# Rotary attention stage rebuilt: token-major projections, and the second feed-forward tiles planned inside the stage

## Chip, cores and metric

The kernel runs on the eight cores of one Trainium2 chip. Each core runs the same program on its own data: four cores share one batch, and each of them ends with 512 of its 2048 tokens. The metric is the device time of the slowest core in microseconds, smaller is better.

## What is computed

Four blocks, each added to the running x (2 batches of 2048 tokens, 256 columns):

```
x = x + attn_a(layernorm(x))    # 8 heads of 128, 2 KV heads, latent 32 per KV head, causal
x = x + ffn(layernorm(x))       # FP4 blocks of 16 quantized and restored for x, hidden and weights; silu(gate) * up
x = x + attn_b(layernorm(x))    # 16 heads of 16, one shared key/value head, rotary on q and k, biases, causal
x = x + ffn(layernorm(x))       # the same weights again
```

In attn_b, q = x Wq + bq (256 columns), k and v = x Wk + bk, x Wv + bv (16 columns each); rotary turns the first 8 of each 16 columns by the token's angle: x * cos + rot(x) * sin. Scores are scaled by 1/4, masked, softmaxed; the output goes through Wo, plus bo.

## The kernel before

Four stages follow one another, with a barrier between them (nc.Block): `attend` for the latent attention (0 to about 430 us of the span), `feed_forward` "first" over 16 token tiles (about 433 to 578), `attend` for the rotary attention, and `feed_forward` "second" over the core's own 4 tiles. Only the last two change.

**The rotary stage** works in 4 chunks of 512 tokens (`CHUNKS`, `CH`). Every core projects keys and values for all 2048 tokens, and queries for its own 128 of each chunk. A unit u is one chunk's queries: 16 heads x 128 = 2048 score rows, against the keys of chunks 0 to u. Two passes over the scores are made.

- *Pieces*, the pass for the row maxima: one 128 x 512 matmul (`piece`, L750-L760) into one of four PSUM slots, and one VectorE reduction of it (`read`, L1087-L1097: L1091 plain, L1096 with the causal mask). Unit u has 16 (u + 1) pieces, 160 in all. Then `finish` (L1099-L1116) takes the maxima of a unit, TensorE turns them (L766), VectorE splits them into two bf16 parts, and two DMAs (L652) put them below the stacked queries.
- *Scores, exp, values*: for each key tile n of the unit, a step is four score matmuls ("banks" of four heads, L802; on the diagonal with a mask matmul, L806) through three PSUM score banks, four Exp activations on ScalarE (L895), and four value matmuls that share the array, one head quarter each (L821). 4 steps in unit 0, up to 16 in unit 3.

The bf16 products keep float32 accuracy by splitting q and k into three bf16 parts and stacking six pairs of parts over 96 partitions.

**Projections before** (feature-major): VectorE norms and normalizes x (`norm` L992, `normalize` L1008, line L1015), TensorE turns it (L709), ScalarE copies it out (L877). `query` (L712, L726) makes q and its rotated twin with features on partitions; VectorE applies bias and cos/sin (L1043); GpSimd splits it in five operations (L925-L929). `key` (L739) makes 16 rows x 512 tokens; VectorE does the rotary sum and the split in seven operations on only 16 partitions (L1064-L1075). `value` (L747) has a product of its own. `stack(c)` on SyncE moves the parts into the stacks: 3 DMAs of q to DRAM (L627), 6 of k (L630), 6 of q back (L633), per chunk.

**Division**: after unit u, ScalarE keeps the output (`keep`, L859), 4 DMAs gather the row sums, VectorE inverts them, one DMA to DRAM and four back spread the inverses, and GpSimd divides (L957; for the last unit L1270, in the second feed-forward).

**Order**: `plan` (L123) writes one static order of operations that all engines follow. It goes through the score steps; after each operation `work` lets `take` (L196) insert projections or pieces whose modelled due time has come (slack 250 ns). It reads all of a unit's pieces before its scores begin (`read_until`, L222).

**The second feed-forward** begins when the rotary stage is over: for each of four tiles the output projection (L1337), add and layernorm statistics, quantization of 256 columns in eight VectorE steps (L487-L495, L1459), turn (L1309), split into high and low, 18 gate/up matmuls (L1318, L1323) into three PSUM banks of its own, Silu (L1371), two copies (L1372, L1380), product (L1447), quantization of 704 columns, turn, 6 down matmuls (L1355: two instructions each), add (L1420), store. Its loop overlaps neighbouring tiles.

## Time and profile before

| what | us |
|---|---|
| median of 3 runs (lowest, highest) | 857.26 (849.6, 862.67) |
| the profiled execution | 849.31 |
| span of its slowest core, core 0 | 847.5 |
| spans of the other cores | 835.9 to 842.0 |
| rotary stage, core 0 | 578.7 to 781.7 |
| second feed-forward, core 0 | 781.7 to 847.5 |

The profiled execution is one run: its 849.31 us are the span and 1.8 us around it. Stage borders are read off the timeline (first norm of the rotary stage, last `keep`). Busy times of an engine over a stretch say how full it was, not what it waited for; TensorE's busy time also contains the pipeline latency of short matmuls.

### The profile page before, as it was taken

The numbers are of one execution on the slowest core, as the hardware profiler recorded it, in microseconds if no ns is written. First come the engines' busy times: TensorE is split into PE (matmuls) and PEld (weight loads), VectorE is DVE, ScalarE is ACT, GpSimd is POOL, SyncE is SP. The second block draws the span as 40 slices with busy tenths as digits, with TensorE's granted clock in tenths as the row PEclk, the third lists the DMA queues.
The fourth block names the chain that finished last, engine by engine and source line by source line (L and its number), as shares of the span: only waits on it lengthen the run. The fifth ranks groups of instructions, "written<-read, shape, count | busy, mean of one in ns | idle before, by whom it ended". The sixth has DMA issues, their size and how long they took to land. (4 is left out here: it accounts for less than half of the span.)

```text
span 847.5 us, 11216 instructions; the slowest of 8 cores (835.9 to 847.5 us)
## 1 busy us (share of the span) xinstructions
PE 729.1 (86%) x3794; PEld 389.7 (46%) x3794; DVE 628.8 (74%) x1366; ACT 307.3 (36%) x622; POOL 304.4 (36%) x227
## 2 busy tenths in 40 slices
PE   0898999999999999789679999886867899988776
PEld 0544444444444443233467777664632222222564
DVE  0684677878788889956589999984887999800594
ACT  0102225445455456545222322220102245586121
POOL 0420016456536467000287888851330000010241
PEclk9988769999999999989899999996966799999788
DMA  8360004004000000000120000000221000010000
GB/s 248 112 153 2 2 2 108 15 15 107 2 1 14 1 15 1 1 14 1 47 113 2 1 1 0 1 1 1 53 59 22 2 14 15 1 39 1 13 7 19
DMA packets 33255, 25.89 MB, mean 31 GB/s; under 512 B 18992, under 2 KB 27568, under 8 KB 32944
## 3 DMA queue, kind: packets, MB, share of 16 engines
q1 hardware_dynamic: 32432, 23.60, 10.3%
...
## 5 line engine op out<-in xcount | busy, mean ns | idle before, releaser
L895 ACT ACTIVATE latent_probs<-latent_ps_scores 128x512 f32<-128x512 f32 (+3 forms) x320 | 152.8, 539 | 174.7 <-PE latent_ps_scores L806 69.2
L951 POOL TENSOR_TENSOR latent_probs<-latent_probs 128x2048 f32<-128x2048 f32 (+2 forms) x30 | 111.1, 3703 | 145.5 <-ACT latent_probs L895 145.4
L1091 DVE TENSOR_REDUCE latent_piece_max<-latent_ps_slot 128x1 f32<-128x512 f32 x192 | 120.9, 682 | 20.9 <-PE latent_ps_slot L758 20.3
L758 PE MATMUL latent_ps_slot<-latent_k_stack,latent_q_stack 96*128 96x512 f32 (+3 forms) x320 | 120.3, 434 | 2.1 <-DVE latent_piece_max L1096 0.8
L802 PE MATMUL latent_ps_scores<-latent_q_stack,latent_k_stack 98*128 98x512 f32 (+3 forms) x320 | 118.2, 419 | 4.4 <-DMA latent_q_stack<-latent_max_part 3.2
L895 ACT ACTIVATE rotary_probs<-rotary_ps_scores 128x512 f32<-128x512 f32 (+3 forms) x160 | 78.0, 537 | 84.4 <-PE rotary_ps_scores L806 61.1
L758 PEld LDWEIGHTS latent_ps_slot<-latent_k_stack,latent_q_stack 96*128 96x128 f32 x320 | 58.9, 202 | 73.7 <-issue 70.6
L802 PEld LDWEIGHTS latent_ps_scores<-latent_q_stack,latent_k_stack 98*128 98x128 f32 x320 | 62.5, 200 | 46.4 <-ACT latent_probs L895 33.7
L1096 DVE CUSTOM_DVE_ANT_0 latent_ps_slot<-latent_ps_slot,future_q 128x128 f32<-128x128 f32 (+3 forms) x128 | 60.1, 514 | 26.5 <-PE latent_ps_slot L758 26.5
L821 PE MATMUL latent_ps_out<-latent_probs,latent_v_tiles 128*32 128x512 f32 (+3 forms) x640 | 76.5, 551 | 0.2
L758 PE MATMUL rotary_ps_slot<-rotary_k_stack,rotary_q_stack 96*128 96x512 bf16 x160 | 62.1, 425 | 10.7 <-DVE rotary_v_tiles L1083 6.5
L1091 DVE TENSOR_REDUCE rotary_piece_max<-rotary_ps_slot 128x1 f32<-128x512 f32 x96 | 58.1, 673 | 4.5 <-PE rotary_ps_slot L758 4.3
L802 PE MATMUL rotary_ps_scores<-rotary_q_stack,rotary_k_stack 98*128 98x512 bf16 (+3 forms) x160 | 51.9, 359 | 7.7 <-ACT rotary_probs L895 4.0
L839 PE MATMUL latent_ps_sums<-latent_probs,ones 128*32 128x512 f32 (+3 forms) x400 | 50.5, 579 | 0.7 <-ACT latent_sums L866 0.7
L1355 PE MATMUL first_f_ps_down<-w_down_T,first_f_hidden_T 128*128 128x256 f32 x192 | 47.4, 398 | 4.2 <-ACT first_f_hidden_T L1377 4.2
L1283 POOL TENSOR_TENSOR first_f_source<-first_f_gate,first_f_up 128x320 f32<-128x320 f32 (+1 forms) x32 | 44.5, 1404 | 11.5 <-ACT first_f_up L1372 11.2
L957 POOL TENSOR_TENSOR rotary_out<-rotary_out,rotary_inverse 128x512 f32<-128x512 f32 x3 | 3.8, 1268 | 121.8 <-DMA rotary_inverse<-rotary_inverse 121.8
L758 PEld LDWEIGHTS rotary_ps_slot<-rotary_k_stack,rotary_q_stack 96*128 96x128 bf16 x160 | 15.1, 102 | 64.4 <-issue 62.9
L1318 PE MATMUL first_f_ps_gate_up<-w_gate_up_T_high,first_f_x_high 128*128 128x512 f32 (+1 forms) x96 | 42.0, 437 | 1.4 <-ACT first_f_x_high L1366 1.4
L1355 PEld LDWEIGHTS first_f_ps_down<-w_down_T,first_f_hidden_T 128*128 128x128 f32 x192 | 36.3, 196 | 13.8 <-ACT first_f_hidden_T L1377 9.2
L1096 DVE CUSTOM_DVE_ANT_0 rotary_ps_slot<-rotary_ps_slot,future_own 128x512 f32<-128x512 f32 x64 | 41.7, 722 | 0.1
L821 PE MATMUL rotary_ps_out<-rotary_probs,rotary_v_tiles 128*32 128x512 f32 (+3 forms) x320 | 37.6, 542 | 0.6 <-ACT rotary_probs L895 0.4
...
## 6 DMA issues: line engine op xcount, KB each, us to landing
...
raw_gu<-in_w_gu SPq DMA_DIRECT2D x1, 1408.0 KB, 12.5
...
```

Of the source, the lines that this page charges most:

```text
L758: last = nc.tensor.matmul(out[:, 0:w], stacks.q[0:MROW, u % att.ring, row * P:(row + 1) * P], stacks.k[0:MROW, g % att.kv_groups, c * CH:c ...
L802: last = nc.tensor.matmul(out[:, :, off:], stacks.k[:, g % att.kv_groups, n * P:(n + 1) * P], att.heads_of(stacks.q[:, u % att.ring, bank ...
L821: last = nc.tensor.matmul(att.heads_of(ps_o[32 * h:32 * h + 32, :], off), stacks.v[:, n, vg:vg + 32], att.heads_of(probs[:, s % att.probs_ ...
L839: last = nc.tensor.matmul(ps_n[32 * h:32 * h + 32, off:CH], kept["ones"][:], probs[:, step_number[u, first] % att.probs_slots, h, off:CH], ...
L895: nc.scalar.activation(att.heads_of(probs[:, s % att.probs_slots, bank], off), att.heads_of(ps_s[number % SCORE_BANKS][:], off), ACT.Exp, ...
L951: nc.gpsimd.tensor_tensor(both, both, more, ALU.add).then_inc(pair_added, 1)
L957: nc.gpsimd.tensor_tensor(o_t[:, u], o_t[:, u], inverse[u % 2][:], ALU.mult).then_inc(divided, 1)
L1091: nc.vector.reduce_max(piece_max[:, u, row, c:c + 1], scored, AX_X).then_inc(slot_read, 1)
L1096: nc.vector.tensor_tensor_reduce(out=scored, in0=scored, in1=future[:, CH - w:CH], scale=1.0, scalar=3 * NEG, op0=ALU.add, op1=ALU.max, ac ...
L1283: nc.gpsimd.tensor_tensor(source[:, D + lo:D + hi], gate[b][:, lo:hi], up[b][:, lo:hi], ALU.mult).then_inc(hidden_ready, 1)
L1318: nc.tensor.matmul(ps_gu[:, span], x_high[b][:, c, :], w[:, c, span], start=c == 0 and w is w_high, stop=False)
L1355: last = nc.tensor.matmul(ps_y[:, 0:D], hidden_t[b][:, c, :], w_down[:, c, :], start=c == 0, stop=c == HB - 1)
```

## The change

The second call of `attend` and the second `feed_forward` go away; one function `attend_own` does both in one block, in an order that a new planner `plan_own` lays out.

- *Projections* become token-major (tokens on partitions). ScalarE normalizes. `query` is one bias matmul (K = 1) and 8 matmuls of 32 x 512 outputs in four column groups; `key` is one bias matmul and 8 matmuls of 48 columns that give k, rotated k and v together. VectorE multiplies by cos or sin (2 operations for q, 3 for k and v, all on 128 partitions). GpSimd and ScalarE alternate in the split (3 + 2 operations for q, 3 + 3 for k). TensorE turns the parts (16 + 4 bf16 matmuls per chunk) straight into PSUM slots, and ScalarE (VectorE for banks 1 and 3 of the first chunk) copies them into the stacks. No DMA is left on this path; cos and sin are loaded as 32 rows, turned once by 16 matmuls, and 4 DMAs make the own tokens' table.
- *Scores* go in pairs of steps: bank 0 of both, bank 1 of both, ...; values once per pair.
- *Second feed-forward*: tile t follows `divide(t)` at once, inside the stage. Its products use the four shared PSUM slots. Up is no longer copied out: VectorE multiplies the gate with up from PSUM. One buffer of each kind instead of two. All eight quantization steps are on VectorE, both scalings on GpSimd.
- *Order*: `Plan.run` is a list scheduler over job streams with assumed times. It always takes the job that can begin first; among jobs that could begin together the lower rank goes first.

Cut to its core:

```diff
+PLACES = (0, 1, 2, 3)
-ROTARY = Attention("rotary", 16, 16, BF16, 3, [...], 1, 16, 0.25, OWN, 4, 4, CHUNKS, 250.0)
+ROTARY = Attention("rotary", 16, 16, BF16, 3, [...], 1, 16, 0.25, OWN, 4, 4, CHUNKS, 250.0, PLACES, 1.5, {})
...
+    def run(self, urgency, tiled=(), switch=90, stall=80):
+                begins = max(at, free[engine])
+                rank = urgency[name]
+                if engine == "PE" and mode and key[0] in tiled:
+                    rank = -1
+                found = (begins, rank, at, name, where)
...
+def plan_own(att):
+    def project(c):
+        p.job("project", "PE", ("query", c), 2600, [("from", "turn_x", c, DC - 1)], holds=True)
+        p.job("rope", "DVE", ("from", "query", c), 700, [("query", c), ("own_tables",)] + earlier("last_q", c - 2), frees=("query", c))
+        p.job("project", "PE", ("key", c), 2000, [("from", "turn_x", c, DC - 1)], holds=True)
...
+        for piece in att.pieces(u):
+            p.job("piece", "PE", piece, max(110, w * 0.425), stacks, holds=True)
+            p.job("read", "DVE", ("from", *piece), 80 + 1.03 * w + 110 * masked, [piece], frees=piece)
...
+    urgency.update({"own": 0.5, "own_bo": 0.5, "project": 1, "from_x": 1, "rope": 1, "parts_ACT": 0.9, "parts_POOL": 0.9,
+                    "into_PE": 0.8, "into_ACT": 0.8, "into_DVE": 0.8})
+    urgency.update({"piece": 3, "read": 2, "values": 4, "scores": 5, "exp": 2})
+    urgency.update(att.ranks)
+    urgency.update({f"tile{t}_{engine}": att.tile_urgency + t / 10 for t in range(len(units)) for engine in ("PE", "DVE", "ACT", "POOL", "SP")})
...
+def tile(p, stream, t):
+    job("PE", ("proj", t), 1750, [("divide", t)], holds=True)
...
+    for s in range(3):
+        job("PE", ("products", t, s), 1450 if s < 2 else 1100, [("from", "turn_xq", t)], holds=True)
+    job("ACT", ("from", "products", t, 0), 3400, [("products", t, 1)] + taken("products", 2), frees=("products", t, 0))
+    job("DVE", ("from", "products", t, 1), 400, [("from", "products", t, 0)] + earlier("quant_h", 7), frees=("products", t, 1))
+    job("DVE", ("from", "products", t, 2), 460, [("products", t, 2), ("from", "products", t, 0)], frees=("products", t, 2))
...
-            attend(nc, kept, ROTARY, None, weights, stacks, probs, out_b)
-        feed_forward(nc, "second", kept, kept["x_own"], OWN // P, own_out, GH, weights,
-                     Last(ROTARY, out_b, lambda h: out_b[32 * h + 16:32 * h + 17, len(ROTARY.units) - 1]), y_out)
+            attend_own(nc, kept, ROTARY, weights, stacks, probs, out_a, out_b, y_out)
...
+                def query(op):
+                    nc.tensor.matmul(out[:], weights.one[:], weights.bq[:], start=True, stop=False)
+                    for k in range(DC):
+                        for t in range(tiles):
+                            own_rows = slice(t * OWN_TILE, (t + 1) * OWN_TILE)
+                            last = nc.tensor.matmul(out[own_rows, :], xn_t[:, k, t * P:t * P + OWN_TILE], weights.wq[:, k, :],
+                                                    start=False, stop=k == DC - 1)
...
+                def turn_q(op):
+                    pe.wait_ge(q_step[c], 5)
+                    for h in range(att.bank_heads):
+                        last = nc.tensor.matmul(out[0:MROW, h * P:(h + 1) * P], q_parts[c % 2][:, bank * att.bank_heads + h].rearrange("p j d -> p (j d)"),
+                                                ident16[:], start=True, stop=True)
...
+                    elif kind == "products":
+                        nc.scalar.activation(gate[:, 0:CH], src[:], ACT.Silu).then_inc(slot_taken, 1)
+                        wait_filled(act, ("products", t, 1))
+                        nc.scalar.activation(gate[:, CH:HID], slot(("products", t, 1))[:, 0:HID - CH], ACT.Silu).then_inc(gate_kept, 1)
```

## Rows read from the trace of the kernel before

**Rows 1.** Stretches of the last two stages: length, busy of each engine, PEclk, DMA.

```profile
core 0: us, PE busy (x) PEld busy (x) DVE busy (x) ACT busy (x) POOL busy (x), PEclk, DMA share, GB/s
578.70:615.70 37.00, 26.65 (x140) 19.57 (x141) 27.97 (x83) 4.76 (x9) 11.41 (x17) 0.81 0.15 35
615.70:639.80 24.10, 14.99 (x52) 7.45 (x52) 20.80 (x51) 1.19 (x1) 5.35 (x8) 0.64 0.26 60
639.80:743.00 103.20, 92.84 (x479) 26.57 (x480) 92.25 (x205) 47.75 (x97) 2.53 (x2) 0.90 0.04 8
743.00:781.70 38.70, 33.57 (x219) 8.59 (x218) 0.25 (x1) 31.90 (x67) 3.64 (x2) 1.00 0.08 19
781.70:794.00 12.30, 8.17 (x26) 5.46 (x26) 6.51 (x22) 0.53 (x2) 3.44 (x6) 0.80 0.09 24
794.00:847.50 53.50, 40.49 (x158) 31.66 (x158) 36.58 (x64) 11.30 (x20) 13.78 (x11) 0.82 0.03 10
```

**Rows 2.** Timeline of the projections and unit 0: start, length, engine, line.

```profile
586.11 2.05 PE L726 MATMUL rotary_ps_slot<-rotary_xn_T,rotary_wq 128*128 128x128 f32 x8 [0.78 <-ACT rotary_xn_T L877]
...
589.90 0.61 DVE L1043 SCALAR_TENSOR_TENSOR rotary_q_cos<-rotary_ps_slot,rotary_bq,rotary_cos 128x128 f32<-128x128 f32 x2 [2.15 <-PE rotary_ps_slot L726]
...
591.17 0.73 POOL L925 TENSOR_TENSOR rotary_q_cos<-rotary_q_cos,rotary_q_sin 128x256 f32<-128x256 f32 x1 [4.84 <-DVE rotary_q_sin L1043]
...
615.73 0.59 PE L758 MATMUL rotary_ps_slot<-rotary_k_stack,rotary_q_stack 96*128 96x512 bf16 x1 [0.77 <-DVE rotary_k_sin L1065]
...
639.61 0.18 DVE L1107 TENSOR_REDUCE rotary_row_max<-rotary_piece_max 128x16 f32<-128x16 f32 x1
...
643.44 0.61 PE L802 MATMUL rotary_ps_scores<-rotary_q_stack,rotary_k_stack 98*128 98x512 bf16 x1 [2.99 <-DMA rotary_q_stack<-rotary_max_part]
```

**Rows 3.** VectorE's groups by line in the rotary stage: count, busy us, mean ns.

```profile
L1091 DVE TENSOR_REDUCE rotary_piece_max<-rotary_ps_slot 128x1 f32<-128x512 f32 x96 | 58.1, 673 | 4.5 <-PE rotary_ps_slot L758 4.3
...
L1015 DVE TENSOR_SCALAR rotary_xn<-x_tok,rotary_moments,rotary_rstd 128x256 f32<-128x256 f32 x16 | 5.5, 409 | 4.7 <-POOL rotary_rstd L918 4.7
L1069 DVE TENSOR_TENSOR rotary_k_cos<-rotary_k_cos,rotary_k_sin 16x512 f32<-16x512 f32 x4 | 4.0, 993 | 0.1
...
L1072 DVE CAST rotary_k_part<-rotary_k_cos 16x512 bf16<-16x512 f32 x4 | 1.7, 415 | 0.1
```

**Rows 4.** VectorE's own timeline while unit 3's pieces are read.

```profile
698.52 16.22 DVE L1091 TENSOR_REDUCE rotary_piece_max<-rotary_ps_slot 128x1 f32<-128x512 f32 x27
...
737.82 0.22 DVE L1107 TENSOR_REDUCE rotary_row_max<-rotary_piece_max 128x16 f32<-128x64 f32 x1
```

**Rows 5.** One step of unit 3's scores: values on TensorE, four Exp on ScalarE.

```profile
753.37 1.07 PE L821 MATMUL rotary_ps_out<-rotary_probs,rotary_v_tiles 128*32 128x512 f32 x8
...
754.79 2.07 ACT L895 ACTIVATE rotary_probs<-rotary_ps_scores 128x512 f32<-128x512 f32 x4 [0.33 <-PE rotary_ps_scores L802]
```

**Rows 6.** Timeline from the last unit's output to the last projection.

```profile
780.84 0.60 ACT L859 ACTIVATE rotary_out<-rotary_ps_out 128x512 f32<-128x512 f32 x1 [0.55 <-PE rotary_ps_out L821]
...
785.53 0.42 DVE L1402 TENSOR_TENSOR x_own<-x_own,second_f_ps_proj 128x256 f32<-128x256 f32 x1 [35.57 <-PE second_f_ps_proj L1337]
...
792.63 1.31 POOL L1270 TENSOR_TENSOR rotary_out<-rotary_out,second_f_quotient 128x512 f32<-128x512 f32 x1
...
793.45 0.38 ACT L1366 ACTIVATE second_f_x_high<-second_f_ps_x_turned 128x256 fp32r<-128x256 f32 x1 [12.01 <-PE second_f_ps_x_turned L1309]
793.85 1.28 ACT L1371 ACT_TABLE_LOAD   x1
...
794.09 3.75 PE L1337 MATMUL second_f_ps_proj<-rotary_wo,rotary_out 128*128 128x256 f32 x8 [0.67 <-POOL rotary_out L1270]
```

**Rows 7.** Gate and up products of the third tile alone, a stretch by tile.

```profile
812.20:818.00 5.80, 5.38 (x14) 4.07 (x15) 0.77 (x2) 0.63 0.00 0
```

**Rows 8.** Timeline of the last tile, from its hidden quantization to the end.

```profile
830.69 0.89 DVE L487 TENSOR_REDUCE second_f_peak<-second_f_source 128x44 f32<-128x704 f32 x1
...
840.33 4.54 PE L1355 MATMUL second_f_ps_down<-w_down_T,second_f_hidden_T 128*128 128x256 f32 x12 [0.90 <-ACT second_f_hidden_T L1377]
844.91 0.42 DVE L1420 TENSOR_TENSOR x_own<-x_own,second_f_ps_down 128x256 f32<-128x256 f32 x1 [8.21 <-PE second_f_ps_down L1355]
```

827 lines of the change are left out of this document (781 added, 46 removed).

## The prediction, made before the changed kernel ran

> **What bounds the kernel now.** I read the stretches of the two changed stages first, since the rest stays. They last 847.5 - 578.7 = 268.8 us and fall into six parts [rows 1]. (a) 578.7 to 615.7: projections, until the first piece; no engine is full. (b) To 639.8: chunk 0's 16 pieces with chunk 3's projection. 16 pieces should take 10.4 us (below), but the stretch takes 24.1: pieces wait behind the slow key split and the projections in the static order. (c) To 743.0: VectorE is the bound. It shows 27 reads in 16.22 us, 0.60 each, with no idle time named [rows 4]; over the whole stretch it is busy 92.25 us; less some 3 for maxima and inversions and 96 plain reads of 0.60, the 48 masked ones take 0.65 each. The pieces end at 737.8. (d) To 781.7: unit 3's scores, values and Exp. VectorE is idle (0.25 us busy), ScalarE has 31.9 of 38.7. A step is four Exp in 2.07 us and 0.33 of idle [rows 5]. (e) To 794.0: a relay of DMAs around one small inversion, then the last divide [rows 6]. (f) The feed-forward tiles, VectorE 36.6 of 53.5 us. So (c) is VectorE-bound, (a), (b) and (e) are latency, (d) is ScalarE and its hand-over with TensorE.
>
> **Part by part.** All sums are in the profiled execution's time (849.31 us; 847.5 span).
>
> *Projections, parts (a) and (b).* VectorE loses the 16 normalizations (5.5 us) and the key chain on 16 partitions: 28 instructions from L1064 to L1075, 0.415 to 0.993 us each, 20.0 us in all [rows 3], as well as q's 4.8. New on it: five operations a chunk, two of 128 x 256 at about 0.42 (the add of that shape [rows 6]) and three of 128 x 64 at about 0.22, 1.5 us a chunk. The 60 DMAs into the stacks go. The chain to the first piece: in the old trace the first query product starts at 586.1, 7.4 us in, and its 8 fp32 matmuls (two instructions each) over 128 columns take 3.8 us, the first half of them 2.05 [rows 2]. The new one has 1 + 2 rounds of 512 columns, 1536 column passes instead of 1024: 5.5 us at the same clock, if four column groups run together as the values do (8 instructions, 1.07 us [rows 5]). Then rotary 1.0, GpSimd three times 0.7 [rows 2], ScalarE 0.75 and 0.6, five hand-overs of 0.2, four bf16 turns and their copies of 0.6 in two pairs, 2.5: 7.4 + 5.5 + 1.0 + 2.1 + 1.35 + 1.0 + 2.5 = 20.9, with the first read 22 us after the start instead of 37. Ends: 18 (query at full clock) and 30 (the eight column-group matmuls one after another, 4 more rounds; and VectorE's norm ahead of it). I take 22. The move of work to ScalarE (12 us of copies and 9 of splits) lies beside VectorE's reading; ScalarE had 47.75 us of 103.2 in (c). If that cover is gone, it is in (d), where none of it falls.
>
> *Pieces.* 96 x 0.60 + 64 x 0.65 = 99.2 us on VectorE, unchanged. What else VectorE must do between the first read and the last: norm of chunk 3 and rotary of two chunks, 5.1; maxima and their split, 0.76 x 3 = 2.3; inversions 0.5; and now feed-forward tiles. One tile costs (6.51 + 36.58) / 4 = 10.8 us of VectorE [rows 1]. Tile 0 can start about 12.5 us after unit 0's output (part (e)'s relay, now beside work), so 59 us into the stage; tile 1 at about 93; tile 2 at about 150, when unit 2 is done. Because tiles rank before pieces (1.5 to 1.8 against 2 and 3) tiles 0 and 1 fall wholly between reads: 21.6 us, and about 3 us of tile 2. Stalls: (c) had almost none. The new order holds three of four PSUM slots for a tile's products, from the first product until ScalarE's Silu and VectorE's product have read them. For some 2 to 4 us a piece has one slot, and then needs fill, hand-over, read and hand-over, about 1.4 us instead of 0.65. That is 1 to 2 us a tile; with chained quantization steps that just miss their turn I take 8 us for all. Ends: 0, and 20, as unit 0's 13.7 us lost in (b) show how a static order with wrong times stalls. Sum: 99.2 + 5.1 + 2.3 + 0.5 + 21.6 + 3 + 8 = 139.7, so the pieces end 162 us into the stage. Before, they ended at 159.1. The time won at the start is spent on tiles 0 and 1. After that, 3.8 us to the first score of unit 3 (639.61 to 643.44 [rows 2]).
>
> *Part (d) with tile 2 in it.* 38.7 us, as before: pairing the steps leaves the same 2.07 us of Exp a step, while the values of two steps (2.1 us) stand between the scores and three banks cover 1.56 us of it, so about 0.5 us of idle a pair for 0.66 before. Tile 2 adds on ScalarE: Silu 0.9, high part 0.4, two turned copies 0.8, and two table loads (Exp to Silu and back) at 1.28 [rows 6]: 4.7 us. On TensorE it adds 48.66 / 4 = 12.2 us as recorded [rows 1], in a stage that has some 5 us free. I take 5, between 0 (tile 2 falls before unit 3) and 12.
>
> The Trainium skill, "ScalarE: Activation LUTs", section "What ACT_TABLE_LOAD costs", puts a drain of 1.38 us beside each load of 1.283, so 2.66 a switch. The trace agrees with the load, and shows no drain: x_high ends at 793.83 and the load begins at 793.85 [rows 6]. By the page tile 2 would cost 2.8 us more here and the time would be 2.8 later; by the row, nothing.
>
> *Tail.* The relay of part (e) is the same, 12.3. But then one tile stands alone instead of four. It is a chain: projection 3.75 at the half clock, from the add to x's high part 793.83 - 785.53 = 8.3, low part 0.5, products 5.8 at clock 0.63 [rows 7], Silu's rest and the product 0.6, and from the hidden quantization's first step to the end 847.5 - 830.69 = 16.8, less a foreign add of 0.4 [rows 6, 8]: 35.35, say 35. Ends: 30 (full clock in projection, products and down, whose 12 instructions take 4.54 at half clock [rows 8]) and 38. Before, (e) and (f) were 65.8; now 47.3. This is the gain of the change.
>
> **Sum.** 22 + 139.7 + 3.8 + 43.7 + 12.3 + 35 = 256.5 us against 268.8: 12.3 less. The profiled time becomes 837.0, a ratio of 0.9855. The three runs have a median of 857.26, 0.9% above the profiled one; I give the median by that ratio: 844.8.
>
> **Rivals.**
>
> *Tiles cost nothing (faster).* If VectorE's stalls are 0, and the reads between are not lengthened, tile 2 is through before unit 3 starts or hides in its gaps, the first read is at 19 and the last tile runs in 31: 19 + 131.7 + 3.8 + 38.7 + 12.3 + 31 = 236.5, 32.3 less: 817.0 profiled, 824.7 as a median. For it: VectorE's old density in (c) [rows 1], and 20 us less work in the projections. Against: the one chain that was ordered this way, (b), lost over half its time.
>
> *TensorE becomes the bound before unit 3 (slower).* Place: between first read and unit 3. TensorE's records there before were 15.0 + 92.8 = 107.8 us in 127.3; with 2.3 tiles of 12.2 (28) and three chunks' projections, three quarters of the 26.65 in (a) (20), it is 156, at a mean clock of 0.85 [rows 1]. That counts latency as work, but the clock was 0.64 in (b), where TensorE stood idle between short matmuls. At 0.75 it is 156 x 0.85 / 0.75 = 177, instead of 139.7: 37.3 more, and 25.0 over the time before: 874.3 profiled, 882.5 as a median. It decides from 152 us on (139.7 + 12.3), where the gain is gone. For it: one in-order stream that now carries tile products of 1.45 us ahead of scores, and four slots for everything. Against: pieces, scores and values use few columns; about 114 us at full clock by their full-speed lengths.
>
> *The change does not reach the end.* If the last unit's relay and tile chain took what (e) and (f) took, 65.8, the sum is 275.0, 6.2 over before: 855.5 profiled, 863.5 as a median. Against: nothing in the chain of one tile needs the other three. It lies in the slower side's share.
>
> **How the numbers follow.** The forecast has 0.48, the faster rival 0.28, the two slower ones together 0.24 (0.18 and 0.06). A change below 2%, 17 us, is about what a measurement of this kernel can't tell from none. The forecast's own range, from its terms' ends without the rivals (stalls 2 to 14, (d) +2 to +9, tail 33 to 37), is 245.5 to 268.5, so 834 to 857 as a median. The range for 8 in 10 reaches to the faster rival's figure and toward the slower: 823 to 872. Faster by over 2% (below 840): the faster rival and 0.12 of the forecast, which has its middle only 5 us above that mark: 0.40. Slower by over 2% (above 874): the TensorE rival's 0.18. Within: the rest, 0.42.
>
> **What would show it.** First piece 22 us after the stage starts, and no stack DMAs. VectorE over 90% busy from there to about 162. Reads of unit 3 end 3 us later into the stage than before, though they started 15 earlier. Unit 3 some 5 us longer. Then 12 us of relay with VectorE idle and 35 us of a single tile at low clock. I am wrong if the pieces end before 150 or after 175, if VectorE is idle a fifth of that stretch, or if ScalarE shows gaps of several us after each Silu.

## The result and the profile after

The changed kernel is slower. Its median is 873.27 us (865.97 to 886.08, 4 runs) against 853.43 for the kernel before on the same chips; the ratio is 1.0278 with a 95% interval of 1.0224 to 1.0332. The forecast was a ratio of 0.9855. In the profiled execution cores 2 to 5 ran at a lower clock (spans 873.0 to 884.2 us at 0.875 to 0.886), so everything below is read on core 6, which did not (862.7 us, clock 0.913). On that core the two last stages took 287.4 us, and 264.1 in the kernel before; the other cores' took 286.9 to 288.1, and core 0's 294.2.

The stretches of those stages on core 6, cut where [rows 1] are cut, but with the reads in four parts, one for each unit's maxima: projections to the first piece, units 0 to 3, unit 3's scores, the relay, the lone last tile.

```profile
core 6: us, PE busy (x) PEld busy (x) DVE busy (x) ACT busy (x) POOL busy (x), PEclk, DMA share, GB/s
575.30:608.70 33.40, 25.52 (x132) 14.78 (x133) 13.47 (x52) 13.51 (x27) 10.31 (x14) 0.59 0.09 19
608.70:634.60 25.90, 22.39 (x157) 12.13 (x155) 13.11 (x43) 15.12 (x35) 7.88 (x17) 0.93 0.00 1
634.60:656.20 21.60, 17.07 (x103) 6.48 (x100) 20.88 (x53) 8.97 (x21) 0.00 (x0) 0.90 0.02 3
656.20:706.90 50.70, 44.66 (x215) 21.98 (x216) 40.03 (x93) 19.29 (x40) 5.09 (x5) 0.84 0.06 14
706.90:763.30 56.40, 50.15 (x266) 20.21 (x264) 49.46 (x110) 26.96 (x56) 2.95 (x4) 0.95 0.03 8
763.30:816.20 52.90, 46.15 (x256) 18.65 (x256) 12.21 (x28) 34.92 (x72) 3.44 (x4) 0.96 0.01 3
816.20:827.20 11.00, 0.00 (x0) 0.00 (x0) 0.25 (x1) 0.05 (x1) 1.26 (x1) 0.64 0.12 26
827.20:862.70 35.50, 17.53 (x46) 12.51 (x46) 11.43 (x25) 3.46 (x6) 2.55 (x3) 0.63 0.01 4
```

Against [rows 1] the reader is to see four things. The first piece comes after 33.4 us (37.0 before, 22 forecast), and PEclk is 0.59 there, so most of that time is at the half clock. From there to unit 3's maxima it takes 25.9 + 21.6 + 50.7 + 56.4 = 154.6 us, in which VectorE is busy 123.5 (an 80% share) and TensorE 134.3 (87%): the two have changed places, for in the second and third stretch of [rows 1] together it was VectorE 113.1 and TensorE 107.8 of 127.3. Unit 3's scores (52.9) have grown too. The tail, 11.0 + 35.5, is what was forecast.

VectorE's groups of lines over these 154.6 us, with the idle time before them and what ended it:

```profile
L1968 DVE TENSOR_REDUCE rotary_piece_max<-rotary_ps_slot 128x1 f32<-128x512 f32 x96 | 61.1, 677 | 9.0 <-PE rotary_ps_slot L1632 9.0
L1970 DVE CUSTOM_DVE_ANT_0 rotary_ps_slot<-rotary_ps_slot,future_own 128x512 f32<-128x512 f32 x64 | 42.2, 724 | 2.1 <-PE rotary_ps_slot L1632 2.1
```

and TensorE's group of pieces in the same stretch:

```profile
L1632 PE MATMUL rotary_ps_slot<-rotary_k_stack,rotary_q_stack 96*128 96x512 bf16 x160 | 59.0, 409 | 13.2 <-DVE rotary_piece_max L1970 9.3 <-DVE rotary_piece_max L1968 2.9 <-ACT latent_out L1792 0.4
```

The reads themselves have not changed (677 ns a mean against the 673 of [rows 3]); but VectorE now idles 9.0 + 2.1 us ahead of them, waiting for TensorE's piece, where [rows 4] had no idle time at all. TensorE waits too: 9.3 + 2.9 us ahead of its pieces, for a slot that VectorE has yet to read. These two rows alone do not say which of the two sets the pace.

| on core 6, us into the stage | first piece | maxima of last unit | last output | end | ratio to before, 95% interval |
|---|---|---|---|---|---|
| before | 36.8 | 158.4 | 202.0 | 264.1 | 1 |
| changed kernel | 33.4 | 188.0 | 240.9 | 287.4 | 1.0278 [1.0224, 1.0332] |
| tiles_last | 33.2 | 162.6 | 229.0 | 274.8 | 1.0123 [1.0086, 1.0160] |
| tile2_last | 33.2 | 187.8 | 238.4 | 285.0 | 1.0180 [1.0160, 1.0199] |
| deferred2 | 33.2 | 161.4 | 212.7 | 281.3 | 1.0155 [1.0113, 1.0196] |
| deferred_single | 33.3 | 157.0 | 204.9 | 274.1 | 1.0096 [1.0065, 1.0126] |
| deferred_half | 33.3 | 152.5 | 205.4 | 271.6 | 1.0062 [1.0041, 1.0084] |
| half_reads | 33.4 | 178.8 | 237.6 | 284.4 | 1.0207 [1.0179, 1.0236] |
| no_bias | 23.9 | 178.3 | 234.2 | 281.1 | 1.0143 [1.0127, 1.0159] |
| warm | 26.5 | 185.0 | 238.9 | 284.9 | 1.0250 [1.0193, 1.0306] |
| pieces_first | 32.3 | 194.7 | 247.8 | 294.0 | 1.0333 [1.0276, 1.0391] |
| single_steps | 33.4 | 185.9 | 241.6 | 287.7 | 1.0257 [1.0223, 1.0291] |
| order_0321 | 33.3 | 181.6 | 232.1 | 277.3 | 1.0128 [1.0078, 1.0179] |
| combo | 33.4 | 174.7 | 213.1 | 261.5 | 0.9943 [0.9921, 0.9964] |
| combo_warm | 25.8 | 167.1 | 205.6 | 253.7 | 0.9895 [0.9858, 0.9932] |
| combo_warm_single | 29.9 | 169.4 | 207.7 | 266.9 | 1.0028 [0.9992, 1.0063] |

One execution's milestones agree with the ratios to within 6 us; where a difference is smaller than that, only the milestones inside the same stretch are used.

### The profile page after: what moved, and what is told of

Its sections match the earlier page's. It is cut to its first block and busy times, and to the rows that moved or that the text cites. A ratio compares the mean times of both kernels' runs of the same rounds, so it can differ in the third digit from the quotient of the medians.

```text
span 884.2 us, 11729 instructions; the slowest of 8 cores (857.4 to 884.2 us)
## 1 busy us (share of the span) xinstructions
PE 755.7 (85%) x3890; PEld 407.8 (46%) x3890; DVE 607.5 (69%) x1344; ACT 332.9 (38%) x683; POOL 297.6 (34%) x228
## 5 line engine op out<-in xcount | busy, mean ns | idle before, releaser
L1336 DVE TENSOR_REDUCE latent_piece_max<-latent_ps_slot 128x1 f32<-128x512 f32 x192 | 121.4, 682 | 27.0 <-PE latent_ps_slot L1003 26.4
L1003 PE MATMUL latent_ps_slot<-latent_k_stack,latent_q_stack 96*128 96x512 f32 (+3 forms) x320 | 127.2, 463 | 1.1 <-DVE latent_piece_max L1341 0.7
L1047 PE MATMUL latent_ps_scores<-latent_q_stack,latent_k_stack 98*128 98x512 f32 (+3 forms) x320 | 122.5, 434 | 4.3 <-DMA latent_q_stack<-latent_max_part 3.2
L1755 ACT ACTIVATE rotary_probs<-rotary_ps_scores 128x512 f32<-128x512 f32 (+3 forms) x160 | 71.7, 553 | 75.8 <-PE rotary_ps_scores L1654 55.7
L1003 PEld LDWEIGHTS latent_ps_slot<-latent_k_stack,latent_q_stack 96*128 96x128 f32 x320 | 63.9, 220 | 76.5 <-issue 73.5
L1047 PEld LDWEIGHTS latent_ps_scores<-latent_q_stack,latent_k_stack 98*128 98x128 f32 x320 | 66.2, 212 | 46.6 <-ACT latent_probs L1140 33.3
L1341 DVE CUSTOM_DVE_ANT_0 latent_ps_slot<-latent_ps_slot,future_q 128x128 f32<-128x128 f32 (+3 forms) x128 | 60.4, 513 | 31.6 <-PE latent_ps_slot L1003 31.3
L1066 PE MATMUL latent_ps_out<-latent_probs,latent_v_tiles 128*32 128x512 f32 (+3 forms) x640 | 80.8, 580 | 0.1
L1632 PE MATMUL rotary_ps_slot<-rotary_k_stack,rotary_q_stack 96*128 96x512 bf16 x160 | 59.0, 409 | 13.2 <-DVE rotary_piece_max L1970 9.3
L1968 DVE TENSOR_REDUCE rotary_piece_max<-rotary_ps_slot 128x1 f32<-128x512 f32 x96 | 61.1, 675 | 9.1 <-PE rotary_ps_slot L1632 9.0
L2254 PE MATMUL first_f_ps_gate_up<-w_gate_up_T_low,first_f_x_high 128*128 128x512 f32 (+1 forms) x96 | 37.0, 386 | 0.0
L2234 POOL TENSOR_TENSOR first_f_quantized<-first_f_work,first_f_scale 128x256 f32<-128x256 f32 (+1 forms) x32 | 32.3, 1009 | 11.5 <-DVE first_f_work L2389 10.4
## 6 DMA issues: line engine op xcount, KB each, us to landing
raw_gu<-in_w_gu SPq DMA_DIRECT2D x1, 1408.0 KB, 12.3
```

Source lines behind the costliest of these rows:

```text
L1003: last = nc.tensor.matmul(out[:, 0:w], stacks.q[0:MROW, u % att.ring, row * P:(row + 1) * P], stacks.k[0:MROW, g % att.kv_groups, c * CH:c ...
L1047: last = nc.tensor.matmul(out[:, :, off:], stacks.k[:, g % att.kv_groups, n * P:(n + 1) * P], att.heads_of(stacks.q[:, u % att.ring, bank ...
L1066: last = nc.tensor.matmul(att.heads_of(ps_o[32 * h:32 * h + 32, :], off), stacks.v[:, n, vg:vg + 32], att.heads_of(probs[:, s % att.probs_ ...
L1336: nc.vector.reduce_max(piece_max[:, u, row, c:c + 1], scored, AX_X).then_inc(slot_read, 1)
L1632: nc.tensor.matmul(out[:, 0:w], stacks.q[0:MROW, own_chunk, row * P:(row + 1) * P], stacks.k[0:MROW, 0, c * CH:c * CH + w], start=True, st ...
L1755: nc.scalar.activation(att.heads_of(probs[:, s % att.probs_slots, bank], off), att.heads_of(ps_s[number % SCORE_BANKS][:], off), ACT.Exp, ...
```

## The experiments

The letters of the theories belong to each expectation and its own group of runs.

### What the order of the work is worth

**Tiles last.** The feed-forward tiles get the lowest rank in the order instead of the highest; everything else stays.

```diff
-ROTARY = Attention("rotary", 16, 16, BF16, 3, [(0, 0), (0, 1), (0, 2), (1, 0), (1, 1), (2, 0)], 1, 16, 0.25, OWN, 4, 4, CHUNKS, 250.0, PLACES, 1.5, {})
+ROTARY = Attention("rotary", 16, 16, BF16, 3, [(0, 0), (0, 1), (0, 2), (1, 0), (1, 1), (2, 0)], 1, 16, 0.25, OWN, 4, 4, CHUNKS, 250.0, PLACES, 6, {})
```

> Only the rank of the in-stage tiles is raised from 1.5 to 6, behind pieces (3), reads (2), scores (5) and exp (2); nothing else differs. Theory A, the loss is the rank: tiles 0 and 1 delay the reads of units 2 and 3, and tile 2 delays unit 3's scores. Then the reads end some 20 us earlier and the time is 12 to 20 us below the changed kernel's, a ratio to the kernel before near 1.005 to 1.015. Theory B, the loss is in the front (59 us until chunk 0's maxima are known, instead of the 32 that I forecast): the rank changes nothing there, and the time stays within 5 us of the changed kernel's, ratio 1.025 or so. Theory C, the loss is the pairing of steps: also within 5 us.

The ratio fell from 1.0278 to 1.0123. Unit 3's maxima came 25.4 us earlier (162.6 against 188.0), but unit 3 then took 229.0 - 162.6 = 66.4 us instead of 52.9, since the tiles moved into it. So half of what the rank costs at unit 3's maxima reaches the end (12.6 us of 25.4), and half only changes its place. And even with nearly all tile work behind the pieces, the maxima come later than before the change (158.4).

**Long units first.** `PLACES = (0, 3, 2, 1)` instead of natural order.

> Only the order of the units is changed, from chunks 0, 1, 2, 3 to 0, 3, 2, 1; tiles still rank first. Theory A in a wider form (unit 3's scores stand alone at the end, 55 us from its last read to its output, with VectorE idle): the last unit is now chunk 1 with 8 steps instead of 16, about 20 us, while the long one lies beside reads; 12 to 20 us below the changed kernel, ratio near 1.005 to 1.015. Theory B (front): unit 0 is still first and the front is the same, no gain, ratio near 1.028. The tail of 47 us stays in both.

1.0128, 10.1 us off the stage. The unit that ends the stage is now a short one, chunk 1's: its output comes 23.0 us after that of the unit before it (209.1). The 232.1 - 181.6 = 50.5 us from the last maxima to the last output hold the rest of chunk 2's scores as well, with TensorE at a clock of 1.00 and VectorE busy 17.2 us of them, mostly with tiles.

**Pairing undone.** Scores, Exp and values of one step at a time, as before the change.

```diff
-banks = [(*steps[s + i], bank) for s in range(0, len(steps), 2) for bank in range(GH) for i in range(2)]
+banks = [(*step, bank) for step in steps for bank in range(GH)]
```

> The pairing of score steps is undone: banks in the order of single steps, values after each step, as in the kernel before. Theory C: in unit 3 a pair takes 5.38 us in the changed kernel and two single steps took 4.80 before; 6 pairs without a mask give 3.5 us, the diagonal and unit 2 little, so 3 to 5 us less, and the pair's 1.36 us of ScalarE idle goes. Theories A and B: unit 3's length changes by those 3 to 5 us only, and the end stays over the kernel before by 20 us, ratio 1.022 to 1.028.

1.0257 and 287.7 us on core 6: nothing to tell from the changed kernel's 1.0278 and 287.4, so the 3 to 5 us expected for the pairing did not come. Unit 3's maxima were 2.1 us earlier, but unit 3 took 55.7 us instead of 52.9, at a clock of 0.91 against 0.96. With tiles in the stage, pairing costs nothing that can be seen; a later run comes back to it without them.

**Pieces ahead of the projections.** The projections of chunks 1 to 3 rank behind the pieces (rank 3.5 instead of 1).

> Only the rank of the projection jobs on TensorE is lowered from 1 to 3.5, behind pieces; tiles still rank at 1.5. The front by queue position: in the changed kernel chunk 0's 16 reads take 25 us because the projections of chunks 1 to 3 go ahead of pieces. Theory B, that delay is carried to the end: maxima of chunk 0 some 12 us earlier, and the time 8 to 12 us below the changed kernel, ratio 1.014 to 1.018. Rival, the projections are TensorE work that only moves to a later place, where tiles and pieces wait for it: maxima of chunk 0 earlier, but the end within 4 us of the changed kernel, ratio 1.022 to 1.03.

Unit 0's maxima came 14.3 us earlier (45.0 against 59.3), unit 3's 6.7 later (194.7 against 188.0), and the last output 6.9 later: more than either expectation had. The work in TensorE's queue is the same, but between the first piece and unit 3's maxima TensorE was busy 142.6 us at a clock of 0.85, against 134.3 at 0.90. Why the clock was lower in this order is not shown. An earlier start of the reads is in any case not carried to the end.

**Only the last two tiles last.** Tiles 0 and 1 keep their rank of 1.5, tiles 2 and 3 get 6.

> Tiles 0 and 1 stay in front of the pieces, tiles 2 and 3 rank last. Against the changed kernel (about 873) and the ordering with all tiles last (about 860 on this scale, last output 226 us into the stage): if tile 2 in the middle of unit 3's scores is what costs (theory C), this one comes within 3 us of the all-last ordering, last output at 225 to 230. If the tiles 0 and 1 in front of reads cost (theory A), it gains less than 5 us over the changed kernel, last output at 238 to 247.

Last output at 238.4, 2.5 us earlier; unit 3's maxima unmoved at 187.8. So most of the 11.9 us that tiles_last took off the last output belongs to tiles 0 and 1 in front of reads, not to tile 2 in the middle of unit 3. The ratio, 1.0180, fell by more than the stage did (2.4 us); the changed kernel's own runs spread widely (865.97 to 886.08), so the stage is the better measure here.

### What bounds the stretch before unit 3

**No tile in the stage at all.** Every tile waits for the last divide. This leaves the rebuilt projections and the paired steps alone. The second line makes a tile's statistics wait until the tile before has used the buffer that they share.

```diff
-job("PE", ("proj", t), 1750, [("divide", t)], holds=True)
+job("PE", ("proj", t), 1750, [("divide", t), ("divide", 3)], holds=True)
-job("DVE", ("stats", t), 350, [("from", "proj", t)])
+job("DVE", ("stats", t), 350, [("from", "proj", t)] + earlier("center"))
```

> The rebuilt projections without any in-stage tile: all four feed-forward tiles wait for the last divide, as before the change. If the tiles in the stage are what costs (theory A, tiles in front of pieces), the last output leaves at most 203 us into the stage, as early as before the change or earlier (last-tile-only ordering got 226 us with tiles 0 to 2 still inside), and the four tiles at the end add some 65 us: 850 to 856. If the rebuilt projections themselves are what costs (theory B: their TensorE work sits between the reads of chunk 0), the last output stays above 215 us into the stage and the time is above 866. My forecast's terms without the tiles would say 22 + 115 + 3.8 + 38.7: last output 180 us into the stage.

This is the run that splits the miss. The stretch between first piece and unit 3's maxima, and unit 3, on core 6 (columns as above):

```profile
610.60:738.80 128.20, 115.57 (x628) 43.53 (x625) 105.75 (x246) 61.05 (x136) 10.38 (x19) 0.87 0.02 6
738.80:790.10 51.30, 40.98 (x229) 11.19 (x230) 1.00 (x4) 30.91 (x67) 1.26 (x1) 0.87 0.03 6
```

and the same stretch of the kernel before, on core 6:

```profile
614.70:736.30 121.60, 102.63 (x487) 31.93 (x488) 112.05 (x254) 45.69 (x89) 7.74 (x10) 0.85 0.08 18
```

128.2 us without any tile. My terms for it without tiles were 139.7 - 24.6 = 115.1 (107.1 if the 8 us of stalls, which I had reasoned from the tiles' slots, go with the tiles), and the kernel before took 121.6 on this core, with VectorE busy 112.1 (92%) and TensorE 102.6 (84%). So VectorE has 6.3 us less in it now, TensorE 12.9 more, and it takes 6.6 us longer. The last output at 212.7 lies between the two theories' bounds (203 and 215), because unit 3 took 51.3 without a tile in it.

**Half of the reads, twice.** The maxima are taken over the first half of each piece's columns; the other half is left out. TensorE's work and the order stay. Once in the changed kernel, once in the one without tiles.

```diff
-scored = slot(op[1:])[:, 0:w]
+scored = slot(op[1:])[:, 0:w // 2]
```

> The maximum pass reads only the first half of each piece's columns, so half of the maximum's inputs are left out; TensorE's work and the static order are unchanged. It takes some 40 us of VectorE's time away. If VectorE sets the pace before unit 3 (my forecast's reading, theory V), the maxima of unit 3 come 30 to 40 us earlier and the time is 835 to 845. If the in-order TensorE stream and the tile chains set it (theory A), they come less than 15 us earlier, and the time is above 858.

> Every tile behind the last divide, and the maxima taken over the first half of each piece's columns alone (half of the maximum's inputs is left out): some 40 us less on VectorE between the first read and unit 3's maxima, which took 126 us with 105.4 of VectorE in them. If VectorE bounds that stretch once the tiles are out of it (my forecast's term for the pieces), unit 3's maxima come over 25 us earlier, before 134 us into the stage, and the time is below 842. If TensorE's records in it (113.4 us of 126, theory A) bound it, they come less than 12 us earlier, after 147, and the time is above 850.

The stretch of half_reads, to be held against the 154.6 of the changed kernel:

```profile
612.30:757.70 145.40, 128.71 (x736) 59.57 (x734) 84.41 (x296) 70.18 (x151) 15.56 (x25) 0.93 0.03 8
```

and that of deferred_half, against the 128.2:

```profile
611.00:730.20 119.20, 107.58 (x625) 43.46 (x624) 70.08 (x246) 59.39 (x133) 10.40 (x19) 0.91 0.03 6
```

VectorE lost 39.1 us (123.5 to 84.4) and the stretch 9.2; without tiles it lost 35.7 us (105.8 to 70.1) and the stretch 9.0. Both expectations named under 12 or 15 us for TensorE's side and over 25 for mine. The medians, 870.19 and 853.49, lie above the lines of 858 and 850. So VectorE's amount of work does not set the length in either order. Not even where VectorE was fullest: unit 1's part of the changed kernel had it busy 20.88 of 21.60 us, and with half of the reads the same part took

```profile
635.20:657.00 21.80, 18.07 (x118) 7.99 (x118) 13.57 (x53) 10.08 (x23) 0.00 (x0) 0.90 0.02 2
```

The two pairs of runs also price the tiles twice, once at full reads, 154.6 - 128.2 = 26.4 us, and once at half, 145.4 - 119.2 = 26.2, where VectorE is busy under 60% and TensorE has 21.1 us more with tiles than without. The price does not go through VectorE's load. Over the eight cores the two runs' stretches took 145.4 to 150.6 us (changed kernel 154.6 to 158.0) and 117.2 to 120.3 (deferred2 126.0 to 129.1), so between the medians of the cores the gains are 7 and 8 us and the price of the tiles 27.6 and 28.7: the reading is the same. The rest is weaker. TensorE is the fuller engine (89% and 90%), but it still waits 6.9 us for reads ahead of its pieces in half_reads, so that it alone sets the length is not shown. And of the 9.2 us only 3.0 reached the end, for unit 3 took 58.8 us at a clock of 0.88 there, against 52.9 at 0.96.

**Bias products left out.** The two row-by-512 products of the queries and those of the keys and values are left out, so the biases are not added.

```diff
-nc.tensor.matmul(out[:], weights.one[:], weights.bq[:], start=True, stop=False)
...
-nc.tensor.matmul(out[:, 0:tiles * 48], weights.one[:], weights.bkv[:].rearrange("o t n -> o (t n)"), start=True, stop=False)
```

> Leaves out the bias products of the projections (two fp32 products of 512 columns and the key's, a row each, 3.07 us a chunk as recorded in chunk 0 at the half clock, half of it at the full clock) with the static order unchanged. If TensorE's in-order stream is the bound up to unit 3's scores (theory A), the first piece comes about 3 us earlier and the last output 6 to 8 us earlier than in the changed kernel: 865 to 867. If the bound is VectorE or a chain of quantization steps (theory V), the last output moves by less than 3 us: 871 to 873.

The last output came 6.7 us earlier, as the TensorE theory had it, but not in the way it said. The first piece came 9.5 us earlier, three times the 3 expected. Before it stand the bias products of two chunks, 5.7 us in the changed kernel (2.07 + 1.00 and 2.04 + 0.59), and without them the clock was higher (0.79 against 0.59): chunk 0's keys took 2.34 us instead of 3.65, the second turn 1.05 instead of 1.93, the second query 1.92 instead of 3.64, 3.9 us together. (On cores 1 and 2, where the clock stayed at 0.63, the first piece came after 27.7 us, which is the 5.7 alone.) After the first piece nothing was gained: 154.4 us against 154.6, although the bias products of the last two chunks, 3.4 us as recorded, were gone.

```profile
604.60:759.00 154.40, 135.29 (x728) 61.27 (x726) 123.97 (x296) 70.84 (x151) 15.81 (x26) 0.87 0.03 8
```

TensorE is busy 135.3 us there against 134.3, at a granted clock of 0.87 against 0.90. The fewer products ran at the half clock more often, and took as long. Busy time times clock is 117.7 against 120.8, 3.1 us less, as the products taken out would have it. So the work did fall, and the lower clock gave it back. It also means that this run can't show that less TensorE work makes the stretch shorter. Whether part of the stretch is hand-over latency rather than TensorE's work is not told apart by these runs.

### What the front waits for

**Warm-up products.** 15 bf16 products of 128 x 512 on idle time, 9 before chunk 0's first turn and 6 before the second query, into a bank that nothing reads then.

```diff
+if op == ("turn_x", 0, 0):
+    keep_warm(9)
+if op == ("query", 1):
+    keep_warm(6)
```

> 15 extra bf16 matmuls of 128x512 that write the still unused output bank are put where TensorE waits in the front: 9 before the first turn of x, 6 before the second query projection. They compute nothing that is read. Theory B in its clock form: TensorE was granted 0.50 of full speed for the 20 us from 580 to 600, where it was 83% busy; if the clock rises earlier, the first query projections of 5.6 us each shrink to 2.9 and chunk 0's maxima come 5 to 12 us earlier, and the time falls by as much if the front decides. Theory A: the maxima may come earlier but the end moves less than 3 us. If the clock does not rise, the added work costs 1 to 4 us in the front.

First piece at 26.5 instead of 33.4. Here is the chain of the changed kernel that this shortens, in its timeline (start, length, engine, line, operation; the count is that of instructions shown as one row):

```profile
583.47 2.07 PE L1582 MATMUL rotary_ps_slot<-rotary_bq,rotary_one 1*128 1x512 f32 x2 [0.69 <-ACT rotary_xn_T L1769]
...
585.46 3.64 PE L1586 MATMUL rotary_ps_slot<-rotary_wq,rotary_xn_T 128*32 128x512 f32 x16
...
589.97 3.65 PE L1598 MATMUL rotary_ps_slot<-rotary_wkv,rotary_xn_T 128*128 128x48 f32 x16
...
594.50 0.67 POOL L1866 TENSOR_TENSOR rotary_q_rest<-rotary_q_whole,rotary_q_parts 128x256 f32<-128x256 f32 x1
...
595.45 2.07 ACT L1742 ACTIVATE rotary_xn<-x_tok,rotary_shift,rotary_rstd 128x256 f32<-128x256 f32 x4 [0.32 <-PE rotary_ps_slot L1574]
...
598.15 2.04 PE L1582 MATMUL rotary_ps_slot<-rotary_bq,rotary_one 1*128 1x512 f32 x2 [2.79 <-ACT rotary_xn_T L1769]
598.25 0.62 ACT L1807 ACTIVATE rotary_q_parts<-rotary_q_rest 128x512 bf16<-128x512 f32 x1
...
598.94 0.67 POOL L1869 TENSOR_TENSOR rotary_q_parts<-rotary_q_rest,rotary_q_parts 128x256 bf16<-128x256 f32 x1 [0.21 <-ACT rotary_q_parts L1807]
...
600.12 3.64 PE L1586 MATMUL rotary_ps_slot<-rotary_wq,rotary_xn_T 128*32 128x512 f32 x16
...
603.69 0.62 PE L1608 MATMUL rotary_ps_slot<-ident,rotary_k_parts 128*96 128x128 bf16 x4
...
605.99 1.99 PE L1598 MATMUL rotary_ps_slot<-rotary_wkv,rotary_xn_T 128*128 128x48 f32 x16
...
608.71 0.88 PE L1632 MATMUL rotary_ps_slot<-rotary_k_stack,rotary_q_stack 96*128 96x512 bf16 x3
```

The query of chunk 0 ends at 589.1, and its bias and 16 products took 2.07 + 3.64 = 5.7 us, which is the 5.5 of my sum. Then the parts run late. GpSimd's rest of q (594.50) waits in GpSimd's fixed order behind the keys' sum, and the keys' products took 3.65 us at the half clock. ScalarE's second part (598.25) waits behind chunk 2's normalization (2.07). The parts are ready at 599.6. And the turn into the stacks, 603.69, waits behind the query of chunk 1, another 2.04 + 3.64 us at the half clock. The stacks are there at 606.1, and the first piece, 608.71, still waits behind chunk 1's keys and chunk 2's turn. In warm the same instructions took:

```profile
583.93 1.99 PE L1598 MATMUL rotary_ps_slot<-rotary_wkv,rotary_xn_T 128*128 128x48 f32 x16
...
589.61 1.09 PE L1582 MATMUL rotary_ps_slot<-rotary_bq,rotary_one 1*128 1x512 f32 x2 [1.50 <-ACT rotary_xn_T L1777]
590.63 1.92 PE L1586 MATMUL rotary_ps_slot<-rotary_wq,rotary_xn_T 128*32 128x512 f32 x16
592.48 0.42 PE L1608 MATMUL rotary_ps_slot<-ident,rotary_k_parts 128*96 128x128 bf16 x4
```

1.99 instead of 3.65 for the keys, 1.09 + 1.92 instead of 2.04 + 3.64 for the second query: nearly the ratio of the two levels, 2.4 and 1.2 GHz. With them the chain is 6.9 us shorter. At the end 2.0 to 2.5 us of it are left: the ratio is 1.0250, inside the interval of the changed kernel. The stretch behind took 158.5 instead of 154.6 on this core. The cores differ here: over the eight of them the front took 25.7 to 30.5 us, and the stretch behind it 154.7 to 158.7.

### What lengthens unit 3

**No tiles and no pairs.** Both edits, deferred2 and single_steps, together.

> The kernel with every tile behind the last divide, and with the pairing of steps undone as well: scores, Exp and values of one step at a time. With pairs, unit 3 took 52.5 us there from its maxima to the output, against 43.6 before; a pair showed 4.03 us of Exp and 1.36 of idle, 5.38, where two single steps took 4.80 before. If the pairing is what lengthens unit 3 (theory P), it takes 45 to 48 us here and the run is 4 to 7 us faster than with pairs: about 858. If what lengthens it is the clock (0.84 there against 1.00 before) and the queue ahead of the maxima's transfer (theory Q), it stays above 50 us and the time within 3 us of 864.

Unit 3 took 47.9 us on core 6 against 51.3 with pairs, and the run's ratio is 1.0096 against 1.0155. Here the pairing shows. (The run's whole gain on core 6 is larger, 7.2 us: unit 3's maxima come 4.4 us earlier as well, in a stretch with a clock of 0.90 against 0.87.) ScalarE's rows of unit 3 in deferred2, eight Exp a row:

```profile
753.61 4.03 ACT L1755 ACTIVATE rotary_probs<-rotary_ps_scores 128x512 f32<-128x512 f32 x8 [2.59 <-PE rotary_ps_scores L1654]
...
764.37 4.03 ACT L1755 ACTIVATE rotary_probs<-rotary_ps_scores 128x512 f32<-128x512 f32 x8 [1.35 <-PE rotary_ps_scores L1654]
769.76 4.03 ACT L1755 ACTIVATE rotary_probs<-rotary_ps_scores 128x512 f32<-128x512 f32 x8 [1.36 <-PE rotary_ps_scores L1654]
776.78 3.92 ACT L1755 ACTIVATE rotary_probs<-rotary_ps_scores 128x512 f32<-128x512 f32 x8 [3.00 <-PE rotary_ps_scores L1654]
```

and in deferred_single, four a row:

```profile
749.04 2.07 ACT L1754 ACTIVATE rotary_probs<-rotary_ps_scores 128x512 f32<-128x512 f32 x4 [0.50 <-PE rotary_ps_scores L1653]
751.61 2.06 ACT L1754 ACTIVATE rotary_probs<-rotary_ps_scores 128x512 f32<-128x512 f32 x4 [0.50 <-PE rotary_ps_scores L1653]
```

A pair costs 5.39 from start to start; two single steps cost 2 x 2.57 = 5.14, and 4.80 before [rows 5]. ScalarE stands idle while the values of two steps run, and three banks don't cover that. (Why a single step idles 0.50 here and 0.33 before is not settled.) The 3.00 us of idle in the last row has TensorE's clock behind it:

```profile
767.47 1.92 PE L1672 MATMUL rotary_ps_out<-rotary_probs,rotary_v_tiles 128*32 128x512 f32 x16
...
772.85 3.49 PE L1672 MATMUL rotary_ps_out<-rotary_probs,rotary_v_tiles 128*32 128x512 f32 x16
```

the same 16 value products in 1.92 us at the full clock and 3.49 near the half. The 2.59 us in the first row stand behind another such group, which took 3.11. The start of unit 3 is late as well. In the timeline, SP's queue and TensorE's first score:

```profile
740.42 2.44 SPq L1532 DMA_DIRECT2D rotary_sums_sq<-rotary_out  x4
742.90 1.22 SPq L1524 DMA_DIRECT2D rotary_q_stack<-rotary_max_part  x2
...
745.37 4.84 PE L1654 MATMUL rotary_ps_scores<-rotary_q_stack,rotary_k_stack 98*128 98x512 bf16 x10 [5.44 <-DMA rotary_q_stack<-rotary_max_part]
```

Unit 3's maxima go to the stack by the transfer at 742.90, ready from 740.6, but SP is at unit 2's sums for 2.44 us. From the maxima (738.8) to the first score it is 6.6 us, and 4.5 in the changed kernel, where unit 2's sums had gone before.

### A version that beats both

**Combo.** Order 0, 3, 2, 1; tiles last; scores, Exp and values ahead of pieces (rank 1). **Combo_warm** adds the 15 warm-up products; **combo_warm_single** undoes the pairing too.

```diff
-PLACES = (0, 1, 2, 3)
+PLACES = (0, 3, 2, 1)
-ROTARY = Attention("rotary", 16, 16, BF16, 3, [(0, 0), (0, 1), (0, 2), (1, 0), (1, 1), (2, 0)], 1, 16, 0.25, OWN, 4, 4, CHUNKS, 250.0, PLACES, 1.5, {})
+ROTARY = Attention("rotary", 16, 16, BF16, 3, [(0, 0), (0, 1), (0, 2), (1, 0), (1, 1), (2, 0)], 1, 16, 0.25, OWN, 4, 4, CHUNKS, 250.0, PLACES, 6, {'exp': 1, 'scores': 1, 'values': 1})
```

> Order 0, 3, 2, 1, tiles at rank 6, exp, scores and values at rank 1. Theory A: both gains of 13 us against the changed kernel (tiles_last and order_0321) are about the same loss seen from two sides, the attention's last part standing alone; together with scores ahead of reads they give 20 to 28 us, ratio 0.994 to 1.003. If they add up and more: below 0.99.

> combo with the 15 extra matmuls of warm in the front. Theory B in its clock form: the front is 9 us shorter, as in warm, and since unit 0 is followed by the long unit 3 whose reads fill VectorE, 4 to 9 us of it reach the end: ratio 0.985 to 0.995. Theory A alone: the same as combo within 3 us.

> The best ordering so far (units 0, 3, 2, 1, tiles last, scores and values ahead of pieces, warm-up products) with the pairing undone. If pairing costs only where a long unit ends the stage, it costs nothing here: within 2 us of the paired one (ratio 0.9895 then). If it costs 0.6 us a pair wherever ScalarE is the pace (theory P), this one is 3 to 5 us faster: ratio about 0.985.

Combo took 842.86 us against 849.98, ratio 0.9943, inside its expectation. Combo_warm took 840.24, ratio 0.9895 with an interval of 0.9858 to 0.9932, inside its own: a gain smaller than the 2% below which I had expected a measurement to tell nothing, but clear of 1. The warm-up products are worth 7.6 us at the first piece on core 6 and 2.6 us between the medians. Combo_warm's stretches on core 6: projections, reads, the last unit's scores, relay, last tiles.

```profile
575.40:601.20 25.80, 22.48 (x146) 12.47 (x149) 13.63 (x52) 13.37 (x27) 10.31 (x14) 0.87 0.11 24
601.20:742.50 141.30, 133.17 (x678) 48.80 (x675) 110.26 (x259) 72.20 (x154) 11.52 (x21) 0.84 0.02 5
742.50:781.00 38.50, 36.64 (x259) 19.85 (x258) 13.58 (x34) 28.16 (x60) 4.64 (x4) 1.00 0.04 12
781.00:792.20 11.20, 3.23 (x10) 2.56 (x11) 9.03 (x21) 0.87 (x2) 3.77 (x4) 0.68 0.08 25
792.20:829.10 36.90, 25.77 (x93) 19.87 (x92) 18.51 (x38) 5.65 (x11) 3.99 (x5) 0.82 0.03 11
```

The reads take 141.3 us with TensorE busy 133.2 of them (94%), the last unit 38.5, in which the end of the scores before it lies too. The tail is 11.2 + 36.9, as long as forecast for a lone tile, but not a lone tile: three tiles' down products stand in it (790.51, 812.76 and 821.40), and TensorE is busy 29.0 us there against 17.5 in the changed kernel. With the order and the front set so, the rebuilt stage gains 1%. Combo_warm_single, at 1.0028, lost 1.3% against combo_warm. Its stretches from the first piece to the last divide are no longer than combo_warm's (139.5, 38.3, 10.7), but its first piece came 4.1 us later on this core (29.9 against 25.8), and what follows the last divide is 48.5 instead of 36.9: the last two tiles run one after the other there. Their down products start 20.5 us apart (814.84 and 835.32 on core 0), in combo_warm 8.6 (817.14 and 825.78). The expectation of 3 to 5 us gained missed, and as the order changed too, it does not price the pairing.

## Why the prediction was wrong

Term by term, forecast against core 6 of the changed kernel:

| term | forecast | measured |
|---|---|---|
| to the first piece or read | 22 | 33.4 |
| to unit 3's maxima | 139.7 | 154.6 |
| to the first score | 3.8 | 4.5 |
| scores of unit 3 | 43.7 | 48.4 |
| relay | 12.3 | 11.0 |
| lone tile | 35 | 35.5 |
| sum | 256.5 | 287.4 |

The forecast was summed from core 0's rows, where the stages took 268.8 us before; core 6 took 264.1, and 4 us of that difference lie in the tail.

**The front failed by 11.4 us.** The failing step is "GpSimd three times 0.7 [rows 2], ScalarE 0.75 and 0.6, five hand-overs of 0.2": I summed the chain as if nothing stood before it. The query's 5.5 was right. I had the half clock in that term, but not for the keys' products and the second query, which stand between chunk 0's parts and their turn in in-order queues. My upper end, 30, did not count them either. Nor did my sum hold chunk 1's keys and chunk 2's turn, the last 2.6 us before the first piece. Warm shows that up to 6.9 us of the front come with the clock alone; no_bias took 9.5, of which 5.7 are the bias products of chunks 0 and 1 and 3.9 a higher clock on the others.

**The stretch to unit 3 failed by 14.9 us, and at least 13.1 of it have nothing to do with tiles.** The failing step is that pieces cost "99.2 us on VectorE, unchanged", with VectorE over 90% busy: a sum over VectorE's work, for a stretch whose length VectorE's work does not set. Deferred2 has 128.2 us where the same terms without tiles give 115.1. Tiles then add 154.6 - 128.2 = 26.4, where I had 24.6 of VectorE's time and, reasoned mostly from the tiles' slots, 8 of stalls. With the 8 counted there, the tiles were put 6.2 too high and the rest, 107.1, was 21.1 too low. That 26.4 lies near 24.6 is no proof that tiles cost VectorE's time: they cost 26.2 with half of the reads too, and less VectorE work shortens the stretch by a quarter of what is taken. What the runs show in its place is that the stretch holds 134.3 us of TensorE's busy time, 31.6 more than before, in an order that tiles and projections enter ahead of pieces. Both marks by which I had said I would be wrong came true: the pieces end after 175 (at 188), and VectorE is idle for a fifth (31.1 of 154.6).

**The rival that TensorE becomes the bound came nearest,** with a chance of 0.18. It puts the stretch's decisive length at 152 us; it took 154.6. That TensorE became the fuller engine and that VectorE's work ceased to set the length is shown; that less TensorE work would shorten the stretch is not, as no_bias gave its gain back through the clock. Its own size was too large: 156 us of records at 0.85 were 134.3 at 0.90, so 882 us where 873 was measured. My argument against it, that pieces, scores and values use few columns, counted columns at the full clock. The stretch ran at 0.93, 0.90, 0.84 and 0.95.

**Unit 3's scores were 4.7 us longer than their term.** The failing step is that pairing leaves "about 0.5 us of idle a pair for 0.66 before". It left 1.36, over six full pairs 3.5 us more (5.39 - 4.80 each). Undoing the pairs took back 3.4 of unit 3's length in the kernel without tiles. Tile 2 is the smaller part. From the first score to the output it is 48.4 us with it and 51.3 - 6.6 = 44.7 without, but the run without it has 2.8 us of idle time behind its two slow groups of values (3.00 - 1.36 and 2.59 - 1.36), which the changed kernel has not. Less these, tile 2 costs 6.5 where I had 5.

Tile 2 on ScalarE in the changed kernel:

```profile
777.08 1.28 ACT L1782 ACT_TABLE_LOAD   x1
778.37 0.60 ACT L1782 ACTIVATE latent_out<-rotary_ps_slot 128x512 f32<-128x512 f32 x1
...
779.21 1.28 ACT L1755 ACT_TABLE_LOAD   x1
```

Load 1.28, Silu, load 1.28, as by the row of [rows 6]. The first Silu starts 0.01 us after its load ends, so the drain of 1.38 us that the Trainium skill ("ScalarE: Activation LUTs", section "What ACT_TABLE_LOAD costs") puts beside a load does not show here either.

**The tail was right:** 46.5 against 47.3. The gain I called the gain of the change is there (15.6 us on core 6, which took 62.1 before; 19 on core 0), and was spent ahead of it: tiles 0 and 1 stand in the order where TensorE is the fuller engine. What a tile's first product does to the reads, in the timeline of the changed kernel:

```profile
657.62 5.47 DVE L1968 TENSOR_REDUCE rotary_piece_max<-rotary_ps_slot 128x1 f32<-128x512 f32 x9
...
661.44 3.75 PE L1682 MATMUL rotary_ps_slot<-rotary_wo,rotary_out 128*128 128x256 f32 x8
...
664.99 1.10 PE L1632 MATMUL rotary_ps_slot<-rotary_k_stack,rotary_q_stack 96*128 96x512 bf16 x3
...
665.24 0.42 DVE L2005 TENSOR_TENSOR x_own<-x_own,rotary_ps_slot 128x256 f32<-128x256 f32 x1 [2.14 <-PE rotary_ps_slot L1682]
...
666.35 1.09 ACT L1755 ACTIVATE rotary_probs<-rotary_ps_scores 128x512 f32<-128x512 f32 x2 [16.75 <-PE rotary_ps_scores L1654]
```

Wo's projection, 8 products at the half clock, holds TensorE for 3.75 us; VectorE's read of nine pieces ends at 663.1, and it idles 2.14 us until the tile's add. Unit 1's scores come behind it, and ScalarE idles 16.75 us until them; most of that is the wait for unit 1's maxima, which come at 656.2, and their transfer, and only about 3.75 us of it are the projection's. The trace of before had the price of this product [rows 6], in the tail, where I took it as such; in the reads I counted only VectorE's 10.8 us a tile.
